# Attention with modulated projections: moving transposed keys on chip from two issuing engines

### What is the reference?

```python
def modulated_linear(x, s, aff_w, aff_b, w, b):
    style = s @ aff_w.T + aff_b
    w_mod = w[None, :, :] * style[:, None, :]
    demod = jax.lax.rsqrt(jnp.sum(w_mod * w_mod, axis=2) + EPS)
    w_mod = w_mod * demod[:, :, None]
    return jnp.einsum('bni,boi->bno', x, w_mod) + b

B, N, F = x.shape            # 32, 512, 512
H, D = 16, F // 16
kx = modulated_linear(x, s, k_aff_w, k_aff_b, k_w, k_b).reshape(B, N, H, D)
q = k = v = kx
scores = jnp.einsum('bnhd,bnjd->bnhj', q, k) / math.sqrt(D)
A = jax.nn.softmax(scores, axis=-1)
out = jnp.einsum('bnhj,bnjd->bnhd', A, v).reshape(B, N, F)
return x + modulated_linear(out, s, o_aff_w, o_aff_b, o_w, o_b)
```

### What was edited?

The keys of batches 2 and 3 no longer go through `k_scratch`; they move within the chip like those of batch 1. All these moves are dealt out in turn to SyncE and GpSimd, eight each (batch 1 had six and ten). Output regroups of batches 0 to 2 are shared too, ten by SyncE and six by GpSimd. The bias of batch 0 goes from GpSimd's round 1 to ScalarE's round 3. In two rounds VectorE takes `finish` ahead of `split_low`.

```diff
-BIASES = {4: 1, 6: 2}
+BIASES = {3: 0, 4: 1, 6: 2}
...
-        K1_SP, K1_POOL = REGROUP[:6], REGROUP[6:]
-
-        def k1_dma(eng, hh, g):
+        OF_POOL = REGROUP[4::2]
+        OF_SP = [hg for hg in REGROUP if hg not in OF_POOL]
+        K_SP, K_POOL = REGROUP[0::2], REGROUP[1::2]
+
+        def kt_dma(eng, b, hh, g):
             dst = kt_in[32 * g:32 * g + 32, C * hh:C * hh + C, :]
-            return eng.dma_start(dst, ks[32 * hh:32 * hh + 32, g, :, :])
+            return eng.dma_start(dst, k_rows(b)[32 * hh:32 * hh + 32, g, :, :])
...
+            def regroup_k(b, part):
+
+                sp.wait_ge(s["proj_out"], C * b)
+                if b > 1:
+                    sp.wait_ge(s["kt_ready"], Q * (b - 1))
+                for hh, g in K_SP[4 * part:4 * part + 4]:
+                    kt_dma(sp, b, hh, g).then_inc(kt_landed[b], DMA)
...
                 if b == 0:
-                    sp.wait_ge(k_stored[2], 2 * DMA)
+                    sp.wait_ge(kt_landed[2], len(K_SP) * DMA)
+                    sp.wait_ge(kt_pool[2], len(K_POOL) * DMA)
                 else:
                     sp.wait_ge(s["split_lo"], C * (B - 1 + b))
-                for hh, g in REGROUP[8 * part:8 * part + 8]:
+                for hh, g in OF_SP[part]:
                     oc_dma(sp, b, hh, g).then_inc(oc_landed[b], DMA)
...
-            regroup_first()
+            for part in range(2):
+                regroup_k(1, part)
             diagonal(2)
-            keep_k(2, 0)
-            keep_k(2, 1)
+            regroup_k(2, 0)
             diagonal(3)
-            regroup_k(2)
-            regroup_out(0, 0)
+            regroup_k(2, 1)
+            regroup_out(0, slice(0, 4))
             diagonal(4)
-            regroup_out(0, 1)
-            keep_k(3, 0)
-            keep_k(3, 1)
+            regroup_out(0, slice(4, 10))
             diagonal(5)
-            regroup_k(3)
-            regroup_out(1, 0)
+            for part in range(2):
+                regroup_k(3, part)
+            regroup_out(1, slice(0, 5))
             diagonal(6)
-            regroup_out(1, 1)
+            regroup_out(1, slice(5, 10))
             diagonal(7)
             for c in range(C):
                 store(0, c)
-            for part in range(2):
-                regroup_out(2, part)
+            regroup_out(2, slice(0, 10))
...
+                if r in BIASES:
+                    for c in range(C if r == 3 else 2):
+                        add_bias(BIASES[r], c)
                 if FILLS[r][1] < FIRST_O:
                     project_out(FILLS[r][1])
-                if r in BIASES:
-                    for c in range(2):
-                        add_bias(BIASES[r], c)
...
                 if r - 1 in SPLITS:
+                    if FILLS[r - 1][1] >= FIRST_O:
+                        finish(FILLS[r - 1][1])
                     for i in range(C):
                         split_low(*SPLITS[r - 1], i)
...
+            def regroup_k(b):
+
+                pool.wait_ge(s["proj_out"], C * b)
+                if b > 1:
+                    pool.wait_ge(s["kt_ready"], Q * (b - 1))
+                for hh, g in K_POOL:
+                    kt_dma(pool, b, hh, g).then_inc(kt_pool[b], DMA)
...
+            def regroup_out(b):
+
+                pool.wait_ge(s["ot_ready"], Q * b + Q)
+                if b == 0:
+                    pool.wait_ge(kt_landed[2], len(K_SP) * DMA)
+                    pool.wait_ge(kt_pool[2], len(K_POOL) * DMA)
+                else:
+                    pool.wait_ge(s["split_lo"], C * (B - 1 + b))
+                for hh, g in OF_POOL:
+                    oc_dma(pool, b, hh, g).then_inc(oc_pool[b], DMA)
...
-            pool.wait_ge(s["proj_out"], C)
-            for hh, g in K1_POOL:
-                k1_dma(pool, hh, g).then_inc(s["k1_pool"], DMA)
+            regroup_k(1)
             for r in range(ROUNDS):
...
                 for q in HEADS.get(r, []):
                     heads_together(q)
-                if r == 1:
-                    for c in range(C):
-                        add_bias(0, c, "x0_biased")
+                if r in (1, 3):
+                    regroup_k(r // 2 + 2)
+                if r in (2, 4, 6):
+                    regroup_out(r // 2 - 1)
```

More of the change, by code:

```diff
@@ L96, in build @@
     wk_v = k_w_t.rearrange("(c p) o -> c p o", p=P)
-    k_scratch = nc.dram_tensor("k_scratch", (B, P, G, C, P), F32, kind="Internal").ap()
     with ExitStack() as ctx:
@@ L153, in build @@
             padded parts_ps parts_out factors_k factors_ko factors_o root_k root_ko root_o split_hi split_lo proj_ps
-            wk_act half_ps kt_act kt_dve oc_act proj_out k1_sp k1_pool kt_ready kd_landed s_ps v_ps
+            wk_act half_ps kt_act kt_dve oc_act proj_out kt_ready kd_landed s_ps v_ps
             max_ready shifted exp_ready sum_ready inv_ready inv_masked
-            prob_ready turned pt_act pt_dve pt_pool vs_ready av_ps ot_ready x0_biased x3_biased x_biased o_out stored""".split()
+            prob_ready turned pt_act pt_dve pt_pool vs_ready av_ps ot_ready x3_biased x_biased o_out stored""".split()
         s = {name: ctx.enter_context(nc.semaphore(name)) for name in names}
@@ L165, in build @@
         x_loaded = sems("x_loaded", B)
-        k_stored = sems("k_stored", B)
         kt_landed = sems("kt_landed", B)
+        kt_pool = sems("kt_pool", B)
         oc_landed = sems("oc_landed", B + 1)
-        oc_pool = sems("oc_pool", 2)
+        oc_pool = sems("oc_pool", B + 1)
         def bank_pair(name):
@@ L183, in build @@
         LAST_OF_POOL = [REGROUP[2::3], REGROUP[1::2]]
-        K_STORES = [slice(0, C - 1), slice(C - 1, C)]
         def by_group(tile):
@@ L578, in split_out @@
                     slot_free("o", b)
-                    act.wait_ge(oc_landed[b], len(REGROUP) * DMA)
+                    act.wait_ge(oc_landed[b], len(OF_SP) * DMA)
+                    act.wait_ge(oc_pool[b], len(OF_POOL) * DMA)
                 split_high("o", b, i)
@@ L586, in split_last_out @@
                 act.wait_ge(oc_landed[b + half], len(LAST_OF_SP[half]) * DMA)
-                act.wait_ge(oc_pool[half], len(LAST_OF_POOL[half]) * DMA)
+                act.wait_ge(oc_pool[B - 1 + half], len(LAST_OF_POOL[half]) * DMA)
                 if half == 0:
@@ L621, in project_out @@
                 elif b == 3 and c == 0:
-                    act.wait_ge(s["k1_sp"], len(K1_SP) * DMA)
-                    act.wait_ge(s["k1_pool"], len(K1_POOL) * DMA)
+                    act.wait_ge(kt_landed[1], len(K_SP) * DMA)
+                    act.wait_ge(kt_pool[1], len(K_POOL) * DMA)
                 nc.scalar.activation(k_rows(b)[:, :, c, :], by_group(bank_of(p)), ACT.Identity,
@@ L630, in add_bias @@
                 rows = xs[:, b, c, :]
-                act.wait_ge(s["split_lo"], C * b)
+                if b == 0:
+                    act.wait_ge(s["proj_ps"], C)
+                else:
+                    act.wait_ge(s["split_lo"], C * b)
                 nc.scalar.activation(rows, rows, ACT.Identity,
@@ L678, in attention_out @@
                 if k == 0 and b >= 2:
-                    act.wait_ge(oc_landed[b - 2], len(REGROUP) * DMA)
+                    act.wait_ge(oc_landed[b - 2], len(OF_SP) * DMA)
+                    act.wait_ge(oc_pool[b - 2], len(OF_POOL) * DMA)
                 if b < B - 1:
@@ L740, in _ @@
                     attention_out(q1 - 2)
+                if r in BIASES:
+                    for c in range(C if r == 3 else 2):
+                        add_bias(BIASES[r], c)
                 if FILLS[r][1] < FIRST_O:
                     project_out(FILLS[r][1])
-                if r in BIASES:
-                    for c in range(2):
-                        add_bias(BIASES[r], c)
                 spread(q0)
                 spread(q1)
-                if r in BIASES:
+                if r in BIASES and r != 3:
                     for c in range(2, C):
@@ L883, in finish @@
                 dve.wait_ge(s["proj_ps"], p + 1)
-                if b == 0:
-                    dve.wait_ge(s["x0_biased"], c + 1)
-                elif b == B - 1:
+                if b == B - 1:
                     dve.wait_ge(s["x3_biased"], c + 1)
                 else:
-                    dve.wait_ge(s["x_biased"], C * (b - 1) + c + 1)
+                    dve.wait_ge(s["x_biased"], C * b + c + 1)
                 nc.vector.scalar_tensor_tensor(out=rows, in0=bank, scalar=demod_o[:, c, b:b + 1], in1=rows,
@@ L937, in _ @@
                         split_low("k", B - 1, i)
-                if r > 0 and FILLS[r - 1][1] >= FIRST_O:
+                if r > 0 and r - 1 not in SPLITS and FILLS[r - 1][1] >= FIRST_O:
                     finish(FILLS[r - 1][1])
@@ L994, in spread @@
                     turned[rows, q % 2, :].rearrange("p (u g f) -> p u g f", u=OCT, g=G)).then_inc(s["pt_pool"], 1)
+            def regroup_k(b):
[4 more added lines that the diff above has]
+                    kt_dma(pool, b, hh, g).then_inc(kt_pool[b], DMA)
```

(15 more changed lines are left out.)

### Where does the old version spend its time?

How to read it: one execution, slowest core, us unless ns; L and a number is a source line. 1 busy time by engine, 2 the same in 40 slices (tenths; PEclk the granted TensorE clock), 3 DMA queues, 4 the chain that set the end, 5 groups by cost and what they waited for, 6 DMA issues and landing times.

```text
span 174.5 us, 5055 instructions; the slowest of 8 cores (170.4 to 174.5 us)
## 1 busy us (share of the span) xinstructions
PE 156.0 (89%) x2082; PEld 127.4 (73%) x2082; DVE 114.4 (66%) x211; ACT 95.4 (55%) x169; POOL 79.3 (45%) x89
## 2 busy tenths in 40 slices
PE   7999596799999999999995999986579997997993
PEld 5788486686788778877864877755457776885992
DVE  1000089995089999995954399996299997418832
ACT  3113814955677747874936459853459879106100
POOL 8249075000019797893097008296007061797000
PEclk9999999999999999999998799999999999999999
DMA  3799996005006705858925667945653433344614
GB/s 104 220 317 280 343 293 223 4 13 115 0 0 174 191 4 120 269 102 143 213 66 137 228 179 153 212 96 122 138 194 113 101 81 135 93 114 150 248 62 178
DMA packets 15734, 25.87 MB, mean 148 GB/s; under 512 B 2768, under 2 KB 6064, under 8 KB 15712
## 3 DMA queue, kind: packets, MB, share of 16 engines
q1 hardware_dynamic: 14736, 24.31, 50.0%
q0 software_dynamic: 736, 1.08, 2.4%
q10 hardware_dynamic: 240, 0.16, 0.4%
HBM read 9.82 MB, written 6.29 MB: 92 GB/s over the span
## 4 chain that ended last, share of the span: by engine, by line
PE 40%; issue 19%; DVE 12%; SPq 12%; DMA 10%; POOL 4%; ACT 1%; DVEq 0%; POOLq 0%; ACTq 0%
PE ps_p L449 13%; SPq L213 6%; PE ps_s L358 5%; DMA kt_in<-k_scratch 5%; PE ps_s L462 3%; PE ps_a L449 3%; DVE split L774 3%; SPq L217 3%; DMA oc<-ot 3%; DVE weights L862 2%; DMA kd<-kt 2%; PE ps_v L426 2%; PE ps_a L426 2%; PE ps_p L426 2%; PE ps_s L426 2%
## 5 line engine op out<-in xcount | busy, mean ns | idle before, releaser
L449 PE MATMUL ps_p<-split,wo 128*128 128x512 f32 (+1 forms) x168 | 36.6, 368 | 4.8 <-DVE split L774 3.5
L449 PEld LDWEIGHTS ps_p<-split,wo 128*128 128x128 f32 x168 | 27.8, 188 | 12.2 <-issue 3.9
L449 PE MATMUL ps_p<-split,wk 128*128 128x512 f32 x144 | 36.1, 401 | 0.0
L449 PEld LDWEIGHTS ps_p<-split,wk 128*128 128x128 f32 x144 | 26.2, 188 | 7.1 <-ACT ks L624 0.8
L980 POOL TENSOR_TENSOR weights<-ex,inv 128x512 f32<-128x512 f32 x16 | 16.9, 1060 | 27.4 <-issue 21.0
L661 ACT ACTIVATE pt<-weights 32x512 f32<-32x512 f32 x32 | 20.1, 627 | 3.9 <-DVE weights L862 3.6
L561 ACT ACTIVATE split<-oc,style 128x512 fp32r<-128x512 f32 (+1 forms) x20 | 11.1, 626 | 18.6 <-DMA oc<-ot 18.6
L774 DVE SCALAR_TENSOR_TENSOR split<-oc,style,split 128x512 fp32r<-128x512 f32 (+1 forms) x20 | 13.4, 731 | 10.9 <-ACT split L561 10.9
L462 PE MATMUL ps_s<-kd,kt 128*32 128x128 f32 x512 | 16.1, 279 | 4.8 <-DMA kd<-kt 4.8
L462 PEld LDWEIGHTS ps_s<-kd,kt 128*32 128x32 f32 x512 | 13.7, 111 | 8.0 <-DMA kd<-kt 6.6
L1005 POOL COPY kt<-kt_in 128x512 f32<-128x512 f32 x12 | 13.7, 1172 | 10.3 <-DMA kt_in<-k_scratch 10.2
(11 more groups left out here) (86 smaller groups left out, 237.6 us busy)
## 6 DMA issues: line engine op xcount, KB each, us to landing
kd<-kt SPq DMA_DIRECT2D x32, 128.0 KB, 2.4
out<-xs SPq DMA_DIRECT2D x16, 256.0 KB, 2.4
xs<-in_x SPq DMA_DIRECT2D x3, 1024.0 KB, 17.0
oc<-ot SPq DMA_DIRECT2D x48, 64.0 KB, 2.1
kt_in<-k_scratch SPq DMA_DIRECT2D x8, 256.0 KB, 6.5
ks<-in_k_w_t SPq DMA_DIRECT2D x4, 256.0 KB, 7.1
xs<-in_x SPq DMA_DIRECT2D x4, 256.0 KB, 7.5
oc<-in_o_w_t SPq DMA_DIRECT2D x1, 1024.0 KB, 14.6
```

The source lines that it names most:

```text
L449: last = nc.tensor.matmul(bank, w[:, a, i, P * c:P * c + P], moving, start=(i == 0 and a == d), stop=(i == C - 1 and a == 1))
```

### How long did it take before?

| | before |
|---|---|
| median of 3 runs | 175.05 us (174.81 to 175.95) |
| the profiled execution: time | 176.31 us |
| its span, slowest core | 174.5 us (cores 170.4 to 174.5) |
| granted TensorE clock, slowest core | 0.99 |
| TensorE (PE) busy | 156.0 us, 89% |
| VectorE (DVE) busy | 114.4 us, 66% |
| ScalarE (ACT) busy | 95.4 us, 55% |
| GpSimd (POOL) busy | 79.3 us, 45% |
| memory read, written | 9.82 MB, 6.29 MB |

### What was predicted before the run?

TensorE, busy 89% of the span, was taken as the bound and its idle time as the loss. Savings of 3.3 and 4.1 us gave 175.05 - 7.4 = 167.7, set at 168.3 us for some loss, 80% range 165.6 to 172.0.

### What happened to the run time?

The kernel now needs 4.3% less time.

| | before | after |
|---|---|---|
| first timing, median of 4 | 174.93 us (174.51 to 175.95) | 167.43 us (166.51 to 168.77) |
| ratio, 95% interval | | 0.957 (0.949 to 0.965) |
| span of the profiled execution | 174.5 us | 166.0 us (cores 163.0 to 166.0) |
| its own time | 176.31 us | 167.76 us |
| TensorE busy, slowest core | 156.0 us, 89% | 154.4 us, 93% |

The account below looks back on a forecast made before the run.

Parts of the forecast that it names:

- The step that early keys free GpSimd, and with it the scores of rounds 4 and 6: Batch 2's keys land by about 81 us, so GpSimd, which stood 6.49 us before its first key copy, would not wait.
- The sum: TensorE saves 3.3 us before the first output projection and 4.1 more from 117.09 to 126.22 us: 175.05 - 7.4 = 167.7.
- The step that output moves also start some 6 us earlier: Moves of the attention's output were to start some 6 us earlier, along with the earlier keys; no saving of its own given.
- The step that the biases' place on GpSimd pays for its eight issues: On GpSimd, removing biases of 4.03 us makes room for eight key issues at some 0.5 us each.
- The way to the other side: Late multiplied keys delay normalisation and scores by 3 us in each of two rounds: about 177 us; slower by over 1%, 0.06.

### Why was the prediction right, and where its account was thin?

**Outcome.** 168.3 us was forecast, within 165.6 to 172.0; 167.43 us was measured, 0.957 of the kernel before (0.949 to 0.965).

**The main cause.** Keys, multiplied keys (the diagonal) and the attention's output now land before TensorE comes to them. On the slowest cores its idle time, the span less its busy time, fell from 18.5 to 11.6 us; its waits of 2.32 and 2.28 us before the scores of rounds 4 and 6 are gone, and the one of 1.98 us before the output projection of round 6 is 0.29. Two things did it together. Keys take one hop on chip instead of a store and a load, and SyncE, which had key moves, multiplied keys and output moves in one order at about 0.6 us an issue, gave half of the key moves and six of sixteen output moves to GpSimd, whose bias went to ScalarE. Neither gives the gain alone: with the keys of batches 2 and 3 on chip but all issued by SyncE the kernel took 179.7 to 180.6 us, 1.020 of before; with only the output moves put back on SyncE the gain was gone (ratio 1.000, 0.996 to 1.004); with the keys put back through memory and the rest as changed about half of it was lost (0.979, 0.968 to 0.989). In this order of issues the road on chip pays only because a second engine issues part of the work.

**The step that early keys free GpSimd, and with it the scores of rounds 4 and 6: right.** GpSimd's first key copy started at 80.98 us against 86.85, after a wait of 0.51 against 6.49, and TensorE's waits of 2.32 and 2.28 us before the scores are gone. With the keys through memory again, waits of 1.70 and 3.01 us came back on a core with a granted clock of 0.99.

**The sum: right.** The gain was added up as time that TensorE no longer stands idle ahead of two output projections. 3.3 us were forecast up to the first of them; on the slowest cores it starts at 96.15 instead of 99.97, 3.8 us earlier (the forecast was about 96.6). 4.1 more were forecast to the projection of round 6: it starts at 118.45 instead of 126.22, 7.8 us in all against 7.4. The medians differ by 7.5.

**The step that output moves also start some 6 us earlier: wrong in its place, right in its effect.** SyncE's first output moves of batch 0 begin later, at 80.93 against 78.40 us, since they wait for the keys; it is the last ones that are issued earlier, from 86.99 us with GpSimd's six at 83.11, where eight had been issued from 91.84. The split starts with no wait for a transfer, where it had waited 3.84 us. The kernel before:

```profile
78.40 4.96 SPq L217 DMA_DIRECT2D oc<-ot  x8
...
91.84 4.97 SPq L217 DMA_DIRECT2D oc<-ot  x8
...
98.36 2.56 ACT L561 ACTIVATE split<-oc,style 128x512 fp32r<-128x512 f32 x4 [3.84 <-DMA oc<-ot]
```

The prediction gave this half of the change no term of its own and did not see that without it the early keys are worth about 1%: with only the key moves changed the kernel took 173.8 to 175.6 us (0.989, 0.979 to 1.000). There eight output moves in a row held SyncE for 5.9 us ahead of the multiplied keys, and the split then waited 5.33 us. So the sum came out right because the change as a whole took away every wait that it counted; which part takes away which, the prediction did not have.

**The step that the biases' place on GpSimd pays for its eight issues: right, and worth more than was said.** Eight issues took 3.95 us where the biases had taken 4.03. With the biases left on GpSimd behind the issues the kernel took 170.9 and 171.2 us against 168.2 to 169.6 on the same chip, with stops of 1.5 to 2.3 us before the scores of round 4. On ScalarE they cost nothing: its next output started at 91.29 us against 91.30; 0.3 us had been forecast.

**The way to the other side** named a queue that brings the multiplied keys late, and 177 us. It did not happen in this kernel, but it is what happened when SyncE issued all key moves of batches 2 and 3: waits of 4.19 and 4.55 us before the scores of rounds 4 and 6, and about 180 us.

**Several issuers.** With all key moves of batches 2 and 3 issued by SyncE, sixteen of 64 KB took it 12.0 us, at 0.59 us each at the median, and one of them landed some 2.0 us after its issue. The Trainium skill (DMA: Bandwidth & Descriptors, Issuing engines are not separate DMA queues) says that moves started by several engines run on the same transfer engines and interleave, and that several issuers save only the sequencer's issue time, which it calls usually small beside the transfer. For one move that agrees with the trace (0.59 against 2.0 us). For sixteen in one queue the issue time was the larger, and with half of it given to GpSimd the kernel took 0.957 of before instead of 1.020. With the output moves back on SyncE, some landed 3.9 to 4.6 us after their issue beside GpSimd's key moves, which fits moves that share transfer engines; no run here shows it by itself.

**The clock.** In the kernel before, the granted clock was 0.79 between 92 and 97 us after a stop of 2.3 us; in the changed kernel it was 1.00. With the output moves back on SyncE alone it was 0.50 between 103 and 108 us, the lower level of 1.2 GHz, after a stop of 4.26 us, and two projections took 8.21 us instead of 5.83. So the late transfer cost 2.4 us there beyond the stop itself.

**What stays open.** No single share of the gain can be given to a part: undone one at a time, the parts lose 2.2 (0.979 against 0.957), 4.3 and 1.1 points, and more than the gain in all. The parts also act on each other: with shared output moves the bias back on GpSimd cost 1.1 points, but with the output moves on SyncE the kernel was faster with the bias on GpSimd (173.8 to 175.6 us) than on ScalarE (175.7 to 178.0). In the faster of these two GpSimd began the keys of batch 3 4.0 to 5.3 us after SyncE's last eight output moves of batch 0 began, in the other 1.8 to 3.3 us, and the slowest of the eight took over 3.5 us to land on two cores against six; that this is the reason is not shown. Not tried were an order of SyncE's queue with the multiplied keys ahead of the output moves and no second issuer, keys through memory issued by GpSimd, and VectorE's changed order by itself.

### What carries over to other kernels?

Count the issues that one queue must make between the moment its data is ready and the moment it is needed, at the cost of an issue by the trace, before replacing few large moves by many small ones: a shorter road can lose to its own queue. Where a queue carries several kinds of transfer, shortening one kind uncovers the next, so that the parts of such a change have to be made together. Before work is given to an engine with a low busy share, look at what stands behind it in that engine's order in that very stage.

### What was not expected of the hardware?

A 64 KB move on chip landed 2.0 to 3.7 us after its issue, by the medians of the groups, whether SyncE or GpSimd issued it. GpSimd's issues were the shorter: for the keys of batch 2 in the changed kernel 0.50 us each at the median, against 0.59 on SyncE, where a single one took 1.26 us. The multiplied keys (128 KB) landed later in the changed kernel, 3.2 us after their issue at the median between 65 and 125 us against 2.4 before, slowest cores; they were issued so early that no matmul of rounds 4 to 6 waited over 0.3 us for them. With the output moves on SyncE alone, issues of four multiplied keys took 2.44 us on one core and 3.48 on another; no run here shows why.
